# A gated cross-attention layer with a long convolution and eight experts: VectorE's order of products, outer product and tree

**Profile.** How to read it: one execution, slowest core, us unless ns; L and a number is a source line. 1 busy time by engine, 2 the same in 40 slices (tenths; PEclk the granted TensorE clock), 3 DMA queues, 4 the chain that set the end, 5 groups by cost and what they waited for, 6 DMA issues and landing times.

```text
span 658.4 us, 10872 instructions
## 1 busy us (share of the span) xinstructions
PE 631.3 (96%) x3135; PEld 522.9 (79%) x3136; DVE 514.0 (78%) x568; ACT 290.5 (44%) x468; POOL 469.5 (71%) x339
## 2 busy tenths in 40 slices
PE   7989999999999999999999999999999999999995
PEld 6778877888888877778778888888888888888874
DVE  6988889988888888878896996999999929550601
ACT  5756565565555655346553233332333333323320
POOL 2977666666666666783188888788989978785952
PEclk9989999999999999989999999999999999999999
DMA  6726666666565665378585666566676645441110
GB/s 182 214 73 203 204 210 211 209 208 198 191 189 196 182 192 159 126 258 324 164 294 189 212 225 195 159 212 219 210 229 224 211 154 174 142 148 47 47 51 19
DMA packets 52643, 119.40 MB, mean 181 GB/s; under 512 B 5868, under 2 KB 6060, under 8 KB 52624
## 3 DMA queue, kind: packets, MB, share of 16 engines
q1 hardware_dynamic: 44464, 101.30, 48.2%
q0 software_dynamic: 4320, 12.72, 5.4%
q10 hardware_dynamic: 3840, 5.15, 2.9%
HBM read 94.08 MB, written 26.64 MB: 183 GB/s over the span
## 4 chain that ended last, share of the span: by engine, by line
PE 60%; DVE 23%; issue 11%; DMA 2%; POOL 1%; ACT 1%; DVEq 1%; ACTq 0%; SPq 0%; POOLq 0%
PE pair L1614 28%; PE bank L1630 15%; PE bank L1498 12%; DVE prod L1267 5%; DVE prod L1235 5%; DVE prod L1270 3%; DVE kv L1199 2%; PE bank L1645 2%; DVE x_res L1245 2%; PE bank L1587 1%; DMA raw<-up_w 1%; DVE kv L1214 1%; DMA x_in<-x_back 1%; POOL hid L858 1%; PE bank L1597 1%
## 5 line engine op out<-in xcount | busy, mean ns | idle before, releaser
L1498 PE MATMUL bank<-kv_hi,strip 128*128 128x512 f32 x640 | 213.5, 402 | 12.4 <-DVE prod L1235 11.3
L1498 PEld LDWEIGHTS bank<-kv_hi,strip 128*128 128x128 f32 x640 | 121.6, 190 | 43.9 <-DVE prod L1235 16.6
L766 POOL TENSOR_TENSOR kv_lo<-kv,kv_hi 128x2048 fp32r<-128x2048 f32 x30 | 138.3, 4609 | 0.9 <-ACT kv_hi L959 0.9
L1498 PE MATMUL bank<-kv_lo,strip 128*128 128x512 f32 x320 | 125.9, 394 | 0.0
L1235 DVE TENSOR_TENSOR prod<-bank,cT 128x512 f32<-128x512 f32 x128 | 83.5, 682 | 20.3 <-PE bank L1498 20.3
L1614 PE MATMUL pair<-gate,xT_hi 128*128 x288 | 90.8, 396 | 1.5 <-POOL xT_lo L836 0.8
L759 POOL TENSOR_TENSOR vc<-kv,skip_b 128x256 f32<-128x256 f32 x32 | 29.6, 924 | 85.9 <-DVE prod L1273 69.4
L1614 PE MATMUL pair<-up,xT_hi 128*128 (+1 forms) x288 | 88.7, 389 | 0.6 <-issue 0.6
L959 ACT ACTIVATE kv_hi<-kv 128x2048 fp32r<-128x2048 f32 x30 | 57.6, 1919 | 46.9 <-DVE kv L1199 36.6
L1498 PEld LDWEIGHTS bank<-kv_lo,strip 128*128 128x128 f32 x320 | 61.1, 191 | 11.3
L1199 DVE TENSOR_TENSOR kv<-pair,cK 128x2048 f32<-128x2048 f32 x30 | 68.7, 2288 | 0.5 <-issue 0.3
(11 more groups left out here) (216 smaller groups left out, 1153.7 us busy)
## 6 DMA issues: line engine op xcount, KB each, us to landing
raw<-gate_w SPq DMA_DIRECT2D x32, 512.0 KB, 3.9
raw<-down_w SPq DMA_DIRECT2D x32, 512.0 KB, 3.9
strip<-kparts SPq DMA_DIRECT2D x15, 1024.0 KB, 5.9
raw<-up_w SPq DMA_DIRECT2D x28, 512.0 KB, 4.2
sorted_x<-fill SPq DMA_DIRECT2D x12, 1056.0 KB, 5.1
xs<-sorted_x ACTq DMA_DIRECT2D x19, 256.5 KB, 2.7
x_in<-x_back SPq DMA_DIRECT2D x16, 256.0 KB, 5.1
cK<-ctx_back SPq DMA_DIRECT2D x16, 256.0 KB, 3.3
```

What stands on the lines that cost most here:

```text
L766: nc.gpsimd.tensor_tensor(kv_lo[u][:, hh, :], kv[:, hh, :], kv_hi[u][:, hh, :].bitcast(f32), ALU.subtract).then_inc(s_klo, 1)
L1498: last = nc.tensor.matmul(y_bank[lb][:, :], strip[u][:, 2 * hh + t, d * P:(d + 1) * P], v[u][:, hh, mb * COL:(mb + 1) * COL], start=(mb == ...
```

**Starting point.**

| what | value |
|---|---|
| time, median of 3 runs | 661.58 us (658.87 to 663.06) |
| profiled execution | 660.36 us, its span 658.4 us |
| TensorE busy, share of the span | 631.3 us, 96% |
| VectorE busy | 514.0 us, 78% |
| GpSimd busy | 469.5 us, 71% |
| ScalarE busy | 290.5 us, 44% |
| mean granted clock of TensorE | 0.993 |

**Reference program.**

```
def _L0_xattn_ref(v, k, bias, x1, x2, num_heads):        # v = layernorm(x), x1 = x2 = ctx
    kv = vr[:, :, :, None, :] * x2r[:, :, None, :, :]    # outer product i x j for each head h
    y = irfft(rfft(kv, n=fft_size) * k_f[...])[..., :L]  # causal convolution with k[h] along L
    y = y + kv * skip
    out = jnp.einsum('bhijl,bhil->bhjl', y, x1r)         # times ctx, summed over i
...
def _L0_ffn_ref(hidden_states, router_w, gate_w, up_w, down_w):
    routing_indices = jnp.argmax(router_logits, axis=-1)
    for e in range(E):
        y = (silu(x @ gate_w[e]) * (x @ up_w[e])) @ down_w[e]
        out = out + jnp.where(routing_indices == e, y, 0)
...
x = x + tanh(g_xattn) * _L0_xattn_ref(_layernorm(x), k, skip, ctx, ctx, 8)
x = x + tanh(g_ffn) * _L0_ffn_ref(_layernorm(x), router_w, gate_w, up_w, down_w)
```

**Change tried.** In stages 1 to 14 the product of block 2 of head 0 stands directly behind those of blocks 0 and 1, in front of `ln1_last`, the outer product of head 1 and the residual. In stage 14 the choice of the experts moves with it: it stood between the tree and the first product, and stands behind the third product now. In stage 15 the first two products stand in front of the tree. Stage 0 keeps its order. No instruction is added or removed.

```diff
                     if before:
                         tree(g - 1, 1 - u)
-                    if choosing:
-                        pick_experts(dve, 0, 0, G1)
                     if not second:
                         product(g, u, n, 0, 0)
...
                     if first:
                         skip_sum(0, 0)
-                    elif again:
+                    product(g, u, n, 0, 2)
+                    if choosing:
+                        pick_experts(dve, 0, 0, G1)
+                    elif not first:
                         ln1_last(g + 2)
-                    if not first:
-                        outer(g + 1, 1 - u, n + u, 1)
+                    outer(g + 1, 1 - u, n + u, 1)
                     if before and not second:
                         residual(g - 1, 1 - u, n - 1 + u)
-                    product(g, u, n, 0, 2)
-                    if first:
-                        outer(1, 1, 0, 1)
                     product(g, u, n, 0, 3)
...
                 def last_stage(g, u, n):
                     places_first(dve)
-                    tree(g - 1, 1 - u)
                     product(g, u, n, 0, 0)
                     product(g, u, n, 0, 1)
+                    tree(g - 1, 1 - u)
                     product(g, u, n, 0, 2)
```

**Effect.** The kernel now needs 1.6% less time.

The changed kernel takes 649.97 us (median of 4 runs, 649.39 to 651.14), the kernel before 661.53 (658.87 to 663.06): a ratio of 0.9843 [0.9817, 0.9868]. The forecast was 651.3 in a range of 648.0 to 656.0. The profiled execution took 650.35 us with a span of 648.3, against 660.36 and 658.4.

The account below looks back on a forecast made before the run. TensorE and VectorE were taken to wait for each other once a stage, over block 2's product. Gains 7.6 + 1.85 + 2.5 = 11.95, less 1.7 for one clock fall, gave 10.25: 661.58 to 651.3 us, range 648.0 to 656.0.

Parts of the forecast that it names:

- Stages 3 to 13, 7.6: Moving block 2's product ends TensorE's one wait a stage, 6.2 us recorded plus overlap, less 0.03 a stage: 7.6 us gained.
- The cover of the second normalization: Slack at a stage's end before TensorE's last transposes need the delayed normalization: 0.2 us or nearly nothing; 0.03 a stage charged.
- The new wait of the reciprocal: In stages 3 to 13, VectorE's second reciprocal would wait some 0.6 us for ScalarE, as the outer product comes later.
- Stages 1 and 2, 1.85: Stage 1's wait and clock fall go, 1.2 us kept after a new TensorE stand; stage 2 gains 0.65: 1.85 us.
- Stages 14 and 15, 2.5: Head 1 of stage 15 starts earlier at full clock: 0.8 + 1.7 = 2.5 us, measured at VectorE's last product.
- The tree ends at 285.0, just as the sum over heads wants it: Stage 15: with two products in front of it, the tree would still finish in time for the sum over heads.
- Rival two: Posed after the result, for the experiments: the last stage's gain comes from the clock alone; no chance given.
- The clock, -1.7: Two new TensorE stands, near 45 and 273 us, cost 0 to 1.7 us each; one fall taken, 1.7 us lost.
- The reading of the skill's page: Throttled clock is the default, so both new TensorE stands would bring a fall: gain 8.55 us instead of 10.25.
- VectorE as the bound: Rival: VectorE's round reaches 17.0 us, so stages 3 to 13 gain 4.4 us less: 655.7 us; chance 0.14.
- The wait that stays: Rival: block 2 waits for something else that ends at the same time, so no gain: 661.6 us; chance 0.07.
- A fall in every stage: Rival: stands before each stage's last transposes make the clock fall, over 1.0 us lost a stage: 673 or more; chance 0.05.

Follow-up runs that it names:

- e: Changed kernel with the product of block 3 of head 0 also in front of the outer product, stages 1 to 14; 653.65 us.
- f: Changed kernel with two 128x1 VectorE instructions, a copy and a product of two SBUF sources, before the outer product of stages 1 to 14; 701.04 us, single run.
- h: Against c: GpSimd's last skip product of group 14 moved behind the low parts of head 1 of stage 15; 647.76 us.
- c: Changed kernel with the choice of experts put back directly behind the tree of stage 14, in front of the products; 648.37 us.
- the repeat: Changed kernel run again word for word, nothing altered; 649.67 us.
- b: Kernel before with only the first two products moved in front of the tree in stage 15; 658.51 us.
- a: Kernel before with only block 2's product moved in stages 1 to 14; choice of experts and stage 15 as before; 651.76 us.

**Why the prediction was right, and where its terms were not.**

The time, 649.97, is 1.3 below the forecast, and the mechanism is the one forecast: the wait was the position of one product, and moving it freed the stages. That the sum came out so near is in part luck. The term of stages 14 and 15 and that of the clock were both off by more than 1.5 us and nearly cancel: by the table, +0.67 - 0.13 - 1.58 + 1.7 = 0.66 us. The other half of the 1.3 is in no term: the medians differ by 11.56, the two profiled executions by 10.01, and the runs of before lie 4 us apart.

*Stages 3 to 13, 7.6 against 8.27.* The wait goes wholly. A stage of TensorE's own work is shorter than the 16.65 forecast: 16.51 (129.25 to 145.76). The forecast took the pace behind the wait from 163.31 to 168.21, 4.90 us for 21 matmuls; in the trace of before the second of them starts at 163.65, 0.34 behind the first, where the usual distance is 0.23 (the line is below), and after the change the same 21 take 4.77 (from 157.56 + 0.23 to 162.56). So a wait cost 0.79 and not 0.66. Against that stand the four waits of the weights, some 0.28 each, which the forecast did not have: 11 x 16.51 + 4 x 0.28 is 182.73 of the 182.84. The cover of the second normalization, put at 0.2 us or nearly nothing, is about 0.3, which e shows: of 0.60 more in front of it, 0.29 comes through. The 0.03 charged for it was not needed. The new wait of the reciprocal is 0.38 a stage, not 0.6. TensorE before, stage 8:

```profile
163.65 0.40 PE L1498 MATMUL bank<-kv_lo,strip 128*128 128x512 f32 x1
```

*Stages 1 and 2, 1.85 against 1.72.* As forecast: the wait and the fall go, TensorE stands for the normalization of group 0 (1.80; the forecast had it from 44.1 to 46.0). The recorded wait in head 1 there is 0.55 instead of the 0.8 for product 3. In stage 1 the tree still stands between products 1 and 2, so there the product is not directly behind the first two.

*Stages 14 and 15, 2.5 against 0.92: mis-sized.* The steps up to the start of head 1 of stage 15 came out. The skip sum is 262.67 - 245.65 = 17.02 behind the start of stage 14 instead of 270.28 - 255.12 = 15.16, 1.86 later (1.8 forecast). Head 1 starts 273.55 - 245.65 = 27.90 behind it instead of 28.80, and the forecast's 283.1 - 255.12 was 27.98. The step that failed is "The tree ends at 285.0, just as the sum over heads wants it". The sum over heads starts at 276.75, which on the clock of before is 276.75 + 9.47 = 286.22: 1.22 later, with 0.86 of idle time recorded. I had counted the routing in front of the tree at its length before; L436 takes 2.17 instead of 0.91 there (275.06 to 275.97 before). The choice of experts, moved back, had delayed GpSimd's low parts by 1.8, and L436 does not end before they do. The other 0.36 lies behind the sum: the first of the L456 instructions takes 0.72 instead of 0.28 and ends at 281.61, while GpSimd's L791 ends at 281.51. Before, that one ended at 287.98, well ahead of the first L456 at 291.73.

Both are held by GpSimd: they have begun, and do not end before its running instruction does. That L436 ends 0.12 to 0.13 us behind the low parts is so in all ten profiles, at lengths from 0.90 to 2.19; f's marks and h's move are the direct tests. The Trainium skill (SBUF — State Buffer, "SBUF: two separate sides") says that a port pair shared by VectorE and GpSimd is locked for a whole instruction, on VectorE's side by an operation with two inputs in SBUF (against a GpSimd operation that reads SBUF) or in a mode that uses both ports; whichever starts first blocks the other. By that page L436 should end with the low parts, and the traces agree. Rival two falls also: c gains 1.82 over the changed kernel in these stages, at full clock in both.

*The clock, -1.7 against 0.* I took one fall behind two new stands. There was none behind either, in the first profile or in the repeat. Stands of 1.80 and 1.83 us left the clock alone, and so did the 1.42 of before and the 2.59 of e; 1.29 and 2.02 of before, 2.02 of b, 2.52 of a and 2.71 of e did not. The length alone does not tell a fall, so the two-of-three count was no better than a guess. The reading of the skill's page as a fall behind every stand, with a gain of 8.55, is refuted for these two.

*The rivals.* VectorE as the bound (655.7): no, but near; the chain from its outer product to the second normalization has only about 0.3 us to spare, and e, one product further, is 653.65. The wait that stays: no. A fall in every stage: no; the matmuls have no recorded wait in the eleven stages, and the clock is 1.00 from 60 to 245 us.

Of what is left at the end, 0.56 us is lost between the last product and the experts: their first matmul starts at 332.60 instead of 342.43, 9.83 earlier, where the last product was 10.39 earlier (294.91 - 284.52). This was not followed further. That the profile of after starts 0.52 later at stage 0, where nothing was changed, is within what profiles of the same stretch show here (27.42 in c to 28.18 in a).

**What to carry to other kernels.**

When two engines wait for each other once a round, look for the one read that frees a buffer and stands behind work that does not need it; moving it is worth the wait only as long as what it passes still has cover, which one more step of the same move measures. Before a short VectorE instruction with both sources in SBUF is put beside a long GpSimd one, count it at the end of the GpSimd one and not at its own length. A choice on which another engine's queue waits may be best left early: here that was worth 1.82 us in the last two stages, with the products behind it.

**What the hardware showed that I had not expected.**

A held VectorE instruction shows no wait in the profile, only a length: 3.04 us in the mean for a product of one column with two SBUF sources, against 0.144 for a copy of one column. The outer product (one source in PSUM) ran beside GpSimd's low parts at its usual 2.28 us (at 46.92 in the kernel after), as did the products with a bank. The tree is held too where its phase brings it there, in stage 2 of the kernel after. VectorE:

```profile
49.12 2.78 DVE L1267 TENSOR_TENSOR prod<-prod 128x2048 f32<-128x2048 f32 x1
```

GpSimd, the low parts that end at 49.75:

```profile
45.14 4.61 POOL L766 TENSOR_TENSOR kv_lo<-kv,kv_hi 128x2048 fp32r<-128x2048 f32 x1
```

It takes 2.78 instead of 2.28, and ends 2.15 after GpSimd. In the loop the phase is another: in stage 8 the tree begins at 148.79, just behind the low parts that end at 148.74, and takes 2.28. That is probably why the order of these two engines shows most at the ends of the convolution. A fall of TensorE's clock after a stand of 1.29 us, and none after 2.59, is what no run here explains.
